# A recurrence in six staggered streams over a step-major Wx, in place of two groups of streams over a row-major Wx

**Trace summary.** The page is one execution under the profiler, slowest core; times in us unless marked ns, Lnnn a source line. Parts: engine busy times, 40 slices in busy tenths (PEclk is TensorE's granted clock), DMA queues, the critical chain, the costliest instruction groups (busy, mean ns, idle before and its releaser), DMA issues.

```text
span 1357.0 us, 21710 instructions
## 1 busy us (share of the span) xinstructions
PE 1256.5 (93%) x6288; PEld 1148.3 (85%) x6288; DVE 1023.1 (75%) x1465; ACT 806.0 (59%) x1521; POOL 611.4 (45%) x551
## 2 busy tenths in 40 slices
PE   5999999999999999999999999999996999999800
PEld 5999999999999999999999999999995766555400
DVE  5587877777777877787777777777778988977780
ACT  3556566665555555556556665555553998888600
POOL 3545554555454445445554554454552003640264
PEclk9999999999999999999999999999998999999955
DMA  8444444444444544454545454545334912990069
GB/s 136 69 72 73 73 82 72 73 77 76 71 73 79 85 80 80 76 118 76 119 78 119 75 125 73 118 77 125 65 83 103 374 52 82 365 403 3 0 239 377
DMA packets 365387, 155.97 MB, mean 115 GB/s; under 512 B 354688, under 2 KB 355616, under 8 KB 362528
## 3 DMA queue, kind: packets, MB, share of 16 engines
q1 hardware_dynamic: 364224, 154.97, 48.4%
q10 hardware_dynamic: 1120, 0.50, 0.2%
HBM read 78.35 MB, written 77.07 MB: 115 GB/s over the span
## 4 chain that ended last, share of the span: by engine, by line
PE 90%; issue 4%; POOL 3%; DVE 1%; DMA 1%; ACT 1%; POOLq 0%; SPq 0%; DVEq 0%; ACTq 0%
PE bank L485 62%; PE bank L555 16%; POOL wxB L763 2%; PE bank L508 2%; PE bank L518 2%; PE bank L519 2%; PE bank L509 2%; PE bank L523 2%; PE bank L525 2%; PE bank L524 2%; DMA work<-x 1%; POOL operands L727 0%; POOL extra L755 0%; DVE extra L918 0%; POOLq L87 0%
## 5 line engine op out<-in xcount | busy, mean ns | idle before, releaser
L485 PE MATMUL bank<-operands 128*128 128x392 f32 (+2 forms) x4608 | 891.5, 347 | 1.4 <-POOL operands L712 1.4
L485 PEld LDWEIGHTS bank<-operands 128*128 128x128 f32 x4608 | 842.5, 188 | 8.6 <-issue 1.9
L912 DVE RECIPROCAL extra<-extra 128x392 f32<-128x392 f32 x128 | 332.4, 2597 | 189.6 <-ACT extra L659 189.5
L727 POOL TENSOR_TENSOR operands<-extra,operands 128x392 fp32r<-128x392 f32 x128 | 138.9, 1085 | 303.9 <-ACT operands L642 303.9
L631 ACT ACTIVATE work<-bank,extra 64x56 f32<-64x56 f32 (+2 forms) x192 | 110.7, 577 | 163.3 <-PE bank L485 162.8
L642 ACT ACTIVATE extra<-bank 128x392 f32<-128x392 f32 x128 | 63.8, 499 | 205.2 <-PE bank L519 205.2
L727 POOL TENSOR_TENSOR operands<-work,operands 128x392 fp32r<-128x392 f32 x128 | 132.2, 1033 | 110.9 <-DVE operands L889 110.9
L719 POOL TENSOR_TENSOR operands<-work,operands 128x392 fp32r<-128x392 f32 (+1 forms) x128 | 126.4, 988 | 94.7 <-ACT operands L631 93.0
L712 POOL TENSOR_TENSOR operands<-work,operands 128x392 fp32r<-128x392 f32 x128 | 120.5, 963 | 12.2 <-ACT operands L615 12.2
L884 DVE SCALAR_TENSOR_TENSOR work<-extra,work 128x392 f32<-128x392 f32 x128 | 111.2, 869 | 13.3 <-DVE extra L877 10.7
L936 DVE SCALAR_TENSOR_TENSOR bank<-wxA,extra,bank 128x196 f32<-128x196 f32 (+1 forms) x194 | 104.3, 579 | 15.0 <-PE bank L555 6.7
(11 more groups left out here) (94 smaller groups left out, 1364.9 us busy)
## 6 DMA issues: line engine op xcount, KB each, us to landing
work<-x SPq DMA_DIRECT2D x64, 392.0 KB, 6.3
t_scratch<-work SPq DMA_DIRECT2D x256, 98.0 KB, 2.4
wx_scratch<-work SPq DMA_DIRECT2D x256, 98.0 KB, 2.4
extra<-t_scratch SPq DMA_DIRECT2D x20, 784.0 KB, 8.1
wxA<-wx_scratch SPq DMA_DIRECT2D x8, 1568.0 KB, 7.1
wxB<-wx_scratch SPq DMA_DIRECT2D x8, 1568.0 KB, 19.0
out<-wxA SPq DMA_DIRECT2D x16, 784.0 KB, 6.0
out<-wxB SPq DMA_DIRECT2D x16, 784.0 KB, 9.1
```

The costliest lines, as they stand in the source:

```text
L485: mm = pe.matmul(o[:, a - first:b - first, :], wk[:, n_conv, half, blk, dx, :], src[:, rows, dx:dx + W], start=(n == 0), stop=(n == last))
L727: pool.tensor_tensor(lo[:, n, :], whole[:, n, :], f32(hi[:, n, :]), ALU.subtract).then_inc(signal, 1)
L912: dve.reciprocal(rs_t[:, k % 2, :], sd_t[:, k % 2, :]).then_inc(rs_done, 1)
```

**Starting point.**

| what | before |
|---|---|
| time, median of 3 (lowest to highest) | 1354.01 us (1352.02 to 1354.98) |
| the profiled execution: its time, its span | 1358.8 us, 1357.0 us |
| busy over the span: TensorE, VectorE, ScalarE, GpSimd | 1256.5, 1023.1, 806.0, 611.4 us |
| mean granted TensorE clock (share of full speed) | 0.967 |
| first VectorE step of the scan starts | 1054.43 us |
| last sigmoid of the scan ends | 1280.77 us |
| last add of t and y on GpSimd ends | 1343.03 us |

**Task.**

```python
def _L1_ffn_ref(x, W, V, gamma, beta):
    Wx = jnp.einsum('bti,hi->bth', x, W)
    flat = Wx.reshape(B * T, H)
    mean = jnp.mean(flat, axis=0)
    var = jnp.var(flat, axis=0)
    Wx = ((flat - mean) * jax.lax.rsqrt(var + BN_EPS) * gamma + beta).reshape(B, T, H)
    Vt = V.T
    def step(yt, wx_t):
        yt = jax.nn.sigmoid(wx_t + yt @ Vt)
        return (yt, yt)
    y0 = jnp.zeros((B, H), dtype=Wx.dtype)
    _, ys = jax.lax.scan(step, y0, jnp.swapaxes(Wx, 0, 1))
    return jnp.swapaxes(ys, 0, 1)
...
x = x + _L0_conv_ref(_gn(x), ...)
t = _to_tokens(x)
t = t + _L1_attn_ref(_ln_t(t), L1_attn_k, L1_attn_v)
t = t + _L1_ffn_ref(_ln_t(t), L1_ffn_W, L1_ffn_V, L1_ffn_gamma, L1_ffn_beta)
```

**Patch.** Every slot now has segments of 28, so 112 segments and 38 steps. There are six streams, two of two slots (224 columns) and four of three slots (336 columns): 228 stream steps. They are staggered: streams 0 and 1 run with stream 2 at half rate in 38 rounds, then two streams at a time half a stream apart, 19 rounds each, then stream 5 alone. Each stream has two PSUM banks that take turns. Wx is written by VectorE and stored a whole image at a time in the order step, segment, so that the 112 columns of a step lie side by side; the first-stage statistics read it there too. The states of the warm-up lie in another order, with 4 words from one column to the next. t is loaded to a place beside the states, the slot before last or the staging buffer, GpSimd makes all the additions of t and y, reading y with 112 words from one token to the next, and writes the sum over t in token order. The loops of the scan are unrolled.

```diff
@@ -55,28 +55,33 @@
 HKV = 2
 STOK = H * W
 SLOTS_ALL = B // 2
-SLOTS_W = SLOTS_ALL // 2
-SEG = [16, 28]
-SEGS = [STOK // n for n in SEG]
-GROUPS = [[(n, 1) for n in range(6)],
-          [(n, 2) for n in range(6, SLOTS_ALL, 2)]]
-STREAMS = max(len(g) for g in GROUPS)
-FIRST_SLOTS = sum(n for _, n in GROUPS[0])
+SLOTS_A = 7
+SLOTS_B = SLOTS_ALL - SLOTS_A
+SEG = 28
+PARTS = 2 * W // SEG
+SEGS = PAIRS * PARTS
 WARM = 10
+STEPS = WARM + SEG
+STREAMS = [(0, 2), (2, 2), (4, 3), (7, 3), (10, 3), (13, 3)]
+PHASES = [((0, 1), (0, 1, 2), 38), ((2, 3), (2, 3), 19), ((3, 4), (3, 4), 19), ((4, 5), (4, 5), 19), ((5,), (5,), 19)]
...
+def turns_of_streams():
+
+    taken = [0] * len(STREAMS)
+    for even, odd, rounds in PHASES:
+        for k in range(rounds):
+            for s in (odd if k % 2 else even):
+                yield s, taken[s]
+                taken[s] += 1
+    assert taken == [STEPS] * len(STREAMS), taken
+
...
+        wx_dram = nc.dram_tensor("wx_scratch", [SLOTS_ALL, P, SEG, PARTS, PAIRS], F32).ap()
...
+            t, at = (wxA, slot) if slot < SLOTS_A else (wxB, slot - SLOTS_A)
+            return t[:, at * STOK:(at + n) * STOK]
+
+        def states_of(slot, n=1):
+
+            return slots_of(slot, n).rearrange("p (a l k) -> p a l k", a=n, l=SEG)
+
+        def in_time(slot, h):
+
+            return slots_of(slot).rearrange("p (l m i) -> p i m l", l=SEG, m=PARTS)[:, h * PAIRS // 2:(h + 1) * PAIRS // 2]
+
+        def first_states(slot, n, shift):
+
+            return before[:, slot:slot + n, shift:shift + SEGS].rearrange("p a (i m) -> p a m i", m=PARTS)
+
+        def bank_of(s, n):
+
+            return ps[s % 4 * 2 + n % 2][:, 0:STREAMS[s][1] * SEGS]
+
+        def t_place(slot):
+
+            return stage.rearrange("p a n -> p (a n)") if slot in (0, 2) else slots_of(max(slot - 2, 0))
...
+            def store_wx(it, j):
+
+                n, slot, half = j % 2, it * (UNROLL // 2) + j // 2, j % 2
+                for par in range(2):
+                    to = wx_dram[slot, halves[half], :, par * PARTS // 2:(par + 1) * PARTS // 2, :]
+                    sp.dma_start(to.rearrange("c l m i -> c l (m i)"),
+                                 wx_t[halves[par], n, :].rearrange("p (l k) -> p l k", l=SEG)).then_inc(wx_out[n], 16)
 
...
+            for slot in range(SLOTS_A, SLOTS_ALL):
+                load_wx(slot)
+
+            def load_t(slot):
+
+                for h in range(2):
+                    sp.dma_start(t_place(slot)[:, h * UNIT:(h + 1) * UNIT],
+                                 pair_of(t_flat, slot)[:, h * UNIT:(h + 1) * UNIT]).then_inc(t_in[slot % 2][h], 16)
 
             load_t(0)
...
+            for slot in range(SLOTS_ALL):
+                for h in range(2):
+                    sp.wait_ge(added, 2 * slot + h + 1)
+                    sp.dma_start(pair_of(out_flat, slot)[:, h * UNIT:(h + 1) * UNIT],
+                                 t_place(slot)[:, h * UNIT:(h + 1) * UNIT]).then_inc(stored[slot % 2], 16)
+                if slot == 0:
+                    sp.wait_ge(checked, 1)
+                    load_t(1)
+                    sp.wait_ge(stored[0], 32)
+                if slot + 2 < SLOTS_ALL:
+                    load_t(slot + 2)
+            for k in range(2):
+                sp.wait_ge(stored[k], 32 * SLOTS_ALL // 2)
...
+            pe.wait_ge(wxA_in, 16 * SLOTS_A)
+            pe.wait_ge(s_done, CHUNKS)
+            pe.wait_ge(sq_h, CHUNKS)
             pe.wait_ge(sd_done, CHUNKS)
-            for grp, streams in enumerate(GROUPS):
-                base = STATES[grp]
-                with pe.Fori(0, WARM // WARM_UNROLL) as it:
-                    for k in range(WARM_UNROLL):
-                        for s, stream in enumerate(streams):
-                            step(grp, s, stream, it * WARM_UNROLL + (base + k), first_states(grp, stream, 1, 1))
-                for s, stream in enumerate(streams):
-                    step(grp, s, stream, base + WARM, first_states(grp, stream))
-                with pe.Fori(0, (SEG[grp] - 1) // PE_UNROLL) as it:
-                    for k in range(PE_UNROLL):
-                        for s, stream in enumerate(streams):
-                            step(grp, s, stream, it * PE_UNROLL + (base + WARM + 1 + k),
-                                 segments(grp, stream)[:, :, :, it * PE_UNROLL + k])
-
-            pe.wait_ge(verdict_done, 7)
+            pe.wait_ge(wx_done, CHUNKS)
+            pe.wait_ge(f_dve, 2)
+
+            def step(s, n):
+                slot, count = STREAMS[s]
+                if n < WARM:
+                    y_prev = first_states(slot, count, 1)
+                elif n == WARM:
+                    y_prev = first_states(slot, count, 0)
+                else:
+                    y_prev = states_of(slot, count)[:, :, n - WARM - 1, :]
+                shape = "p (a k) -> p a k" if n > WARM else "p (a m i) -> p a m i"
+                dims = dict(a=count) if n > WARM else dict(a=count, m=PARTS)
+                need(pe, y_ready[s], n)
+                pe.matmul(bank_of(s, n).rearrange(shape, **dims), vt_bd, y_prev, start=True, stop=True
+                          ).then_inc(vy_ready[s], 1)
+
+            for s, n in turns_of_streams():
+                step(s, n)
+
...
+            def step(s, n):
+                slot, count = STREAMS[s]
+                act.wait_ge(pre_ready[s], n + 1)
+                if n < WARM:
+                    dst = first_states(slot, count, 1)
+                    src = bank_of(s, n).rearrange("p (a m i) -> p a m i", a=count, m=PARTS)
+                else:
+                    dst = states_of(slot, count)[:, :, n - WARM, :]
+                    src = bank_of(s, n).rearrange("p (a k) -> p a k", a=count)
+                act.activation(dst, src, ACT.Sigmoid, bias=wx_s[:, 9:10]).then_inc(y_ready[s], 1)
+
+            for s, n in turns_of_streams():
+                step(s, n)
...
+            def compare(s):
+
+                slot, count = STREAMS[s]
+                for k in range(slot, slot + count):
+                    assumed = first_states(k, 1, 1)[:, 0]
+                    pool.wait_ge(y_ready[s], STEPS)
+                    i = pool.tensor_tensor(assumed, assumed, states_of(k)[:, 0, SEG - 1, :].rearrange(
+                        "p (m i) -> p m i", m=PARTS), ALU.subtract)
+                i.then_inc(checked, 1)
+
+            for s, (first, count) in enumerate(STREAMS):
+                compare(s)
+                for slot in range(first, first + count):
+                    for h in range(2):
+                        place = t_place(slot)[:, h * UNIT:(h + 1) * UNIT].rearrange("p (i m l) -> p i m l", m=PARTS, l=SEG)
+                        pool.wait_ge(t_in[slot % 2][h], 16 * (slot // 2 + 1))
+                        pool.tensor_tensor(place, place, in_time(slot, h), ALU.add).then_inc(added, 1)
...
+                        if cc == 0:
+                            need(dve, wx_out[j % 2], (it * UNROLL + j - j % 2) * 16)
+                        to = wx_t[:, j % 2, :].rearrange("p (l m i) -> p i m l", l=SEG, m=PARTS // 2)[:, cc * CP:(cc + 1) * CP]
+                        by_step = "p (i m l) -> p i m l"
+                        dve.tensor_tensor(to, psU[:, 0:CN].rearrange(by_step, i=CP, l=SEG),
+                                          rs_t[:, n, :].rearrange(by_step, i=CP, l=SEG), ALU.mult).then_inc(wx_done, 1)
...
+            def step(s, n):
+                slot, count = STREAMS[s]
+                if n == 0:
+                    if slot < SLOTS_A:
+                        dve.wait_ge(wxA_in, 16 * SLOTS_A)
+                    else:
+                        dve.wait_ge(wx_in[s], 16 * count)
+                    if s >= 4:
+                        dve.wait_ge(y_ready[s - 4], STEPS)
+                dve.wait_ge(vy_ready[s], n + 1)
+                bank = bank_of(s, n).rearrange("p (a k) -> p a k", a=count)
+                dve.scalar_tensor_tensor(bank, states_of(slot, count)[:, :, (n - WARM) % SEG, :], wx_s[:, 7:8],
+                                         bank, ALU.mult, ALU.add).then_inc(pre_ready[s], 1)
```

More of the change, by code:

```diff
@@ L57 @@
 SLOTS_ALL = B // 2
-SLOTS_W = SLOTS_ALL // 2
-SEG = [16, 28]
-SEGS = [STOK // n for n in SEG]
-GROUPS = [[(n, 1) for n in range(6)],
-          [(n, 2) for n in range(6, SLOTS_ALL, 2)]]
-STREAMS = max(len(g) for g in GROUPS)
-FIRST_SLOTS = sum(n for _, n in GROUPS[0])
+SLOTS_A = 7
[3 more added lines that the diff above has]
+SEGS = PAIRS * PARTS
 WARM = 10
[L66 to L69, removed]
+STEPS = WARM + SEG
+STREAMS = [(0, 2), (2, 2), (4, 3), (7, 3), (10, 3), (13, 3)]
+PHASES = [((0, 1), (0, 1, 2), 38), ((2, 3), (2, 3), 19), ((3, 4), (3, 4), 19), ((4, 5), (4, 5), 19), ((5,), (5,), 19)]
 HANDOVER_TOL = 2.0 ** -17
 UNIT = STOK // 2
[L72 to L76, removed]
 OPERAND_WORDS = 2 * (PAIRS + ODD_PAIRS) * PW + 2 * 2 * 2 * 3 * P + 8 * CN + 4 * P
-WORK_WORDS = SLOTS_W * STOK - OPERAND_WORDS
+WORK_WORDS = SLOTS_B * STOK - OPERAND_WORDS
 EXTRA_WORDS = 6850
```

(149 more changed lines are left out.)

26 lines of the change are left out of this document (4 added, 22 removed).

**Predicted.** TensorE bounded the scan before; after, step latency over 114 rounds would. Scan 251 plus 10 for warm-up is 261 us, 35 more; minus 33 behind it, plus 2 in the first stage: +4 and a little, 1358 us, range 1320 to 1396.

**Effect.** Change in run time: +1.7%.

The changed kernel takes 1376.27 us (1374.81 to 1377.97), the kernel before beside it 1353.26 us: a ratio of 1.017, 95% interval 1.0152 to 1.0187. It is 23 us slower.

A forecast was written before the change was run, and what follows sets the result against it.

The forecast's parts named there:

- The forecast of +4 us: Whole kernel: 35 us more in the scan, 33 given back behind it, 2 added in the first stage.
- That throughput is no limit: Scan: packed columns need less engine time, so with two streams in flight one step's latency, paid in 114 rounds, limits.
- 2.3 us for a step of 336 columns: Scan: matmul 0.85, VectorE 0.5, ScalarE 0.55, hand-overs 0.4 us; with 1.9 to 2.0 for 224 columns, 251 us.
- 10 us for warm-up states four words apart: Scan's warm-up: 0.2 to 0.3 us added in some 40 rounds, judged by the spread sigmoid.
- "A little more" for a sinking clock: Scan: a little on top of +4 us for a clock that sinks when one stream runs alone.
- a clock that sinks throughout: TensorE: the slower way, its clock sinking to 0.50, adds up to 35 us and gives 1393 us.
- 43 us behind the scan in place of 76: Behind the scan: six additions, 27 us, plus comparisons and last store, 16 us; gives back 33 us.
- 2 us in the first stage: First stage: TensorE's, with VectorE's scattered writes fitting in its idle time; 2 us added.
- The way to be faster: Hand-overs and packed steps nearer 1.8 us at 224 and 2.0 at 336 columns; 37 us behind the scan; faster 0.43.

**Why the prediction was right in its direction and short in two of its terms.**

The prediction was 1358 us, 1320 to 1396, with slower a little more likely than faster (0.51 to 0.43); 1376.27 us was measured, 23 us slower than before. The forecast of +4 us hardly names a direction, and that it came within 18 us is in part luck: errors of some 25 and 45 us cancelled in it.

The main cause of the outcome is in the scan, 281.1 us in place of 229.6 (1054.43 to 1284.00 us in the trace of before); behind it 36.7 us were won. A round lets each stream in flight take one step. With only one to three streams in flight, nearly every one of 114 rounds lasts as long as the latency of one step, so little was gained from columns that are cheaper to process; and two things lengthened that latency. The larger is that the warm-up states lie four words apart: with them packed alone, in a kernel for measuring whose segments start from the states of other segments, it took 1334.09 us, 42 us less, and its scan 239.9 us. The smaller is the TensorE clock at 0.50: with it held by added matmuls alone the kernel took 1360.91 us, 15 us less. With both it took 1320.64 us and the scan 225.5 us, 4 us less than before. That the number of rounds is what is left was shown by undoing the stagger alone, so that three streams are always in flight and 76 rounds are left: 184.1 us of scan, even with the warm-up spaced, which is 82.5 us less than with the clock alone held, and 1331.15 us in all. With three streams and packed warm-up states nothing was measured.

Point by point:

- That throughput is no limit and the latency of a step, paid in 114 rounds, is: right outside the warm-up. No engine was full over the scan, and a round of one, two or three streams of 336 columns took 2.07 to 2.08 us at full clock. In the first warm-up rounds, where three streams share TensorE, it was nearly full (18.25 of 20 us from 1060 to 1080).
- 2.3 us for a step of 336 columns, 1.9 to 2.0 for 224, 251 us together: too long. At a full clock and packed, the step of 336 took 2.07 us and the rounds of the first phase 1.67 us, which with the start and the passages between phases made a scan of 225.5 us. Matmul (0.85), VectorE (0.58 for an estimate of 0.5) and ScalarE (0.55) were sized well; the hand-overs are 0.09 us in sum, not 0.4.
- 10 us for warm-up states four words apart: this is the term that failed. It was counted as 0.2 to 0.3 us a round by the sigmoid alone. A round with a stream in warm-up is 0.91 us longer, of which the sigmoid makes 0.31 and the matmul, which reads these states, 0.59. Packing was worth 41 us. The price could be read from the trace before: a step of 224 columns spaced 28 words kept TensorE busy for 0.80 us and two packed matmul records for 0.53, the sigmoid took 670 ns spaced and 451 packed; by columns that is an estimate of 0.4 + 0.33 us for 336.
- "A little more" for a sinking clock: it was 14.5 us, 12 of them where one stream runs alone (51.7 against 39.4 us). The sinking was seen where foreseen, and in the phases of two streams too, where it cost about 2 us. What a clock that sinks throughout costs, put at 35 us, was not measured.
- 43 us behind the scan in place of 76: 36.3 were measured, in place of 73.0. The 226 and 76 us of the kernel before put the end of its scan 3.2 us too early; their sum, and so the forecast, is not touched by it. An addition with y read at the wide stride took 4.28 us, for an estimate of 4.5.
- 2 us in the first stage: 1.2 were measured, and TensorE was busy for 900 of 900 us there in spite of 80 us more of VectorE.
- The way to be faster, 220 us of scan with no penalty in the warm-up and 1312 us, is nearly the kernel with both causes taken away (225.5 and 1320.64 us). Its 1312 us lay outside the stated range, though it was called the strongest way to be faster.

So steps estimated 25 us too long hid warm-up and clock that were some 45 us too small. The 4-word spacing is what the sum had most wrong: 28 words apart or only 4, a column cost the sigmoid and the matmul the same.

The Trainium skill says in "SBUF — State Buffer", section "Door 1: The DMA port swizzle", that SBUF has lines of 16 bytes, that consecutive accesses need to fall on the same line for full bandwidth, and that each step to a new line pays. The trace agrees: four words of fp32 are 16 bytes, and the sigmoid of 336 columns took 864 ns so spaced and 541 packed. The same note says that "how far you can stride for free depends on dtype: 4 fp32"; here a stride of 4 was not free, and the measurement decides. No run tried a spacing of two or three words, so that the line is the cause is not shown.

**What to carry to other kernels.**

When a recurrence is cut into streams, count rounds times the latency of one step beside each engine's throughput: making steps cheaper pays only as long as enough streams are in flight to keep an engine full, and a stagger that shortens the tail but leaves fewer streams in flight can cost more than it gives back. Here it cost 97.0 us of scan and gave back 51.4 us behind it, against three streams always in flight. Whatever lies on the latency chain counts in full in every round, so look at each operand's spacing in SBUF also in a side phase such as a warm-up; a small step of four fp32 words cost the sigmoid as much as one of 28. TensorE with idle time can lose its clock, which then lengthens the very chain that left it idle: where one stream ran alone it was busy 10.46 of 20 us at a clock of 0.50, and a round took 2.73 us in place of 2.07.

**What the runs showed of the hardware that was not expected.**

- A spacing of 4 words costs a column as much as one of 28. The sigmoid lost 323 ns on 336 columns at 4 words (864 against 541), 0.96 ns a column, and 219 ns on 224 columns at 28 words in the kernel before (670 against 451), 0.98 ns a column. A matmul of 336 columns, with its two records, took 1.44 us instead of 0.85. Where TensorE had no idle time, a step took it 28 us / 24 = 1.17 us for 336 columns at 4 words and 40 us / 50 = 0.80 us for 224 at 28 words, 3.5 and 3.6 ns a column.
- Halving the clock hardly slowed the matmul on spaced states, 1.44 us at 1.00 and 1.54 at 0.50, but nearly doubled the step's packed one, 0.85 and 1.50 us.
- GpSimd's addition of 1568 columns took 4.28 us with y read 112 words apart, against 3.54 with both inputs packed, 21% more. The Trainium skill puts it at about 2.9 in place of 1.9 cycles per element for steps over 8 bytes ("GPSIMD Engine Reference", section "Performance pitfalls for Q7 kernels"), a half more; here one of the two inputs is spread and one is not.
- VectorE's multiplication of 1776 elements with two inputs in SBUF can run for as long as GpSimd's additions beside it. In the kernel with three streams always in flight it took 27.18 us beside six additions (start, us, what, from the chain):

```profile
1267.67 25.33 POOL wxB L766 x6
1293.01 1.30 POOL extra L756 x3
1294.33 27.18 DVE extra L950
```

In the changed kernel, also with GpSimd's additions beside it, it took 6.05 us. It goes the other way too: in the kernel before, with VectorE busy back to back beside it, one of six additions on GpSimd took 15.30 us where the others' median is 3.48 (shortest, median, longest in ns):

```profile
L763 POOL TENSOR_TENSOR wxB<-wxB,extra x6: 3481/3482/15300, 1304.0 to 1346.2; 128x1568 f32<-128x1568 f32 x6
```

That one engine holds up the other was not isolated in a run of its own. The Trainium skill says in "GPSIMD Engine Reference", section "Specifications", that the SBUF interfaces of GpSimd are shared with VectorE, with contention for VectorE's instructions with two SBUF inputs.
- What lets the clock sink was not settled. It was 0.97 with TensorE busy 34.58 of 50 us where the warm-up states are packed, and 0.54 with 16.82 of 20 in warm-up rounds with spaced states.
